# Down stage of a quantized feed-forward: more gelu kept on chip, three input buffers laid over the up stage's, first piece in parts, last tiles one by one

## The diff under test

The last 16 units of gelu (1024 tokens) stay on chip instead of 8. The down stage has three input buffers instead of four; they and one half of the bf16 buffer lie over the up stage's input buffers, the other half over the first layer's weights. The first three loads are issued within the up stage. The order of the chunks is changed so that the two that are kept (6 and 7) come third and sixth. The first piece is worked in parts of 1, 1 and 2 feature tiles; the last piece is multiplied token tile by token tile, with a semaphore for each. Lines that only pass names on are cut from the diff.

```diff
@@ constants
-KEPT = 8
+KEPT = 16
+IN_RING = 3
@@ stage_up
-        xs = sb("x_scaled", [P, NX, D], F32)
-        xq = sb("xq", [P, NQ, D], BF16)
-        xqT = sb("xqT", [P, 2, DC, S], BF16)
-        g = sb("gelu", [P, NG, S], F32)
+        xs, xq, xqT = k.x_scaled, k.xq, k.xqT
...
-        gelu = lambda u: g[:, u % NG] if u < STORED else k.kept[:, u - STORED]
-        RUNS = [(SPLIT, 1), (SPLIT + 1, 1), (SPLIT + 2, 2)] + [(u, 4) for u in range(SPLIT + 4, STORED, 4)] + [(u, 2) for u in range(STORED, UNITS - 2, 2)] + [(UNITS - 2, 1), (UNITS - 1, 1)]
+        RINGED = STORED + NG
+        slot = lambda u: u % NG if u < RINGED else u - STORED
+        gelu = lambda u: k.kept[:, slot(u)]
+        RUNS = [(SPLIT, 1), (SPLIT + 1, 1), (SPLIT + 2, 2)] + [(u, 4) for u in range(SPLIT + 4, RINGED, 4)] + [(u, 2) for u in range(RINGED, UNITS - 2, 2)] + [(UNITS - 2, 1), (UNITS - 1, 1)]
...
             for u in range(STORED):
                 sp.wait_ge(gelu_done, done("H", u))
                 sp.dma_start(d["G"][u // FC][u % FC], gelu(u)).then_inc(stored[u % NG], 16)
+            sp.wait_ge(quantized, TILES - PER)
+            sp.wait_ge(xq_turned, TILES)
+            sp.wait_ge(multiplied, done("H", FC * (TC - 1) - 1))
             for i in range(NG):
                 sp.wait_ge(stored[i], 16 * STORED // NG)
+            for at in range(IN_RING):
+                load_hidden(sp, d, k, at)
...
-                if NG <= i < STORED:
+                if NG <= i < RINGED:
                     act.wait_ge(top_step, run_of(i - NG) + 1)
                     act.wait_ge(stored[i % NG], 16 * (i // NG))
@@ new, ahead of stage_down
+CHUNKS = [0, 1, 6, 2, 3, 7, 4, 5]
+HQ = 4
+ORDER = [(n, q) for n in CHUNKS for q in range(FC // HQ)]
+LOADED = [o for o in ORDER if o[0] < 2 * B - 2]
+
+def load_hidden(sp, d, k, at):
+    n, q = LOADED[at]
+    sp.dma_start(k.g_in[:, at % IN_RING], d["G"][n // 2].rearrange("m p t -> p m t")[:, q * HQ:(q + 1) * HQ, (n % 2) * HALF:(n % 2 + 1) * HALF]).then_inc(k.g_loaded[at % IN_RING], 16)
@@ stage_down
-        NG = 4
-        g = sb("g_in", [P, NG, Q, HALF], F32)
-        hq = sb("hq", [P, 2, FC, HALF], BF16)
+        Q, NG = HQ, IN_RING
+        PARTS = [(0, 0, 1), (0, 1, 1), (0, 2, 2)] + [(c, q * Q, Q) for c in range(CH) for q in range(NQ) if c + q > 0]
+        last_part = lambda n, q: max(i for i, (c, m, _) in enumerate(PARTS) if (CHUNKS[c], m // Q) == (n, q))
...
-        CHUNKS = [CH - 2, 0, 1, 2, CH - 1, 3, 4, 5]
-        ORDER = [(n, q) for n in CHUNKS for q in ((2, 3, 0, 1) if n >= CH - 2 else range(NQ))]
-        LOADED = [o for o in ORDER if o[0] < CH - 2 or o[1] < NQ - 2]
...
-            for at, (n, q) in enumerate(LOADED):
-                if at >= NG:
-                    sp.wait_ge(quantized, ORDER.index(LOADED[at - NG]) + 1)
-                sp.dma_start(g[:, at % NG], ...).then_inc(g_in[at % NG], 16)
+            for at in range(NG, len(LOADED)):
+                sp.wait_ge(quantized, last_part(*LOADED[at - NG]) + 1)
+                load_hidden(sp, d, k, at)
...
             def finish(c, t):
-                if t == 0:
+                if c == CH - 1:
+                    dve.wait_ge(tile_multiplied, t + 1)
+                elif t == 0:
                     dve.wait_ge(multiplied, c + 1)
...
             clip(0)
-            for i in range(PIECES):
-                c, q = divmod(i, NQ)
+            for i, (c, m, _) in enumerate(PARTS):
                 if i == 0:
                     round_off(0)
-                if i + 1 < PIECES:
+                if i + 1 < len(PARTS):
                     clip(i + 1)
                 if i > 0:
                     round_off(i)
-                if c >= 1 and q == 1:
+                if c >= 1 and m == Q:
                     for t in range(4):
                         finish(c - 1, t)
...
+            def product(c, m, t):
+                return nc.tensor.matmul(banks[4 * (c % 2) + t][:], hq[c % 2][:, m, t * P:(t + 1) * P],
+                                        k.w_int[:, 1, m * D:(m + 1) * D], start=(m == 0), stop=(m == FC - 1))
+
+            for i, (c, first, many) in enumerate(PARTS):
+                pe.wait_ge(quantized, i + 1)
+                if first == 0 and c >= 2:
+                    pe.wait_ge(y_ready, 4 * (c - 1))
+                if i < len(PARTS) - 1:
+                    for m in range(first, first + many):
+                        for t in range(4):
+                            last = product(c, m, t)
+                    if first + many == FC:
+                        last.then_inc(multiplied, 1)
+                else:
                     for t in range(4):
+                        for m in range(first, first + many):
+                            last = product(c, m, t)
+                        last.then_inc(tile_multiplied, 1)
@@ build
         k.kept = sb("gelu_kept", [P, KEPT, S], F32)
+        space = sb("ffn_space", [P, 20 * D], F32)
+        k.x_scaled = space[:, 0:8 * D].rearrange("p (i e) -> p i e", e=D)
+        k.xq = space[:, 8 * D:9 * D].bitcast(BF16).rearrange("p (i e) -> p i e", e=D)
+        k.xqT = space[:, 9 * D:17 * D].bitcast(BF16).rearrange("p (i c t) -> p i c t", i=2, c=DC)
+        k.g_in = space[:, 0:12 * D].rearrange("p (i m t) -> p i m t", i=IN_RING, m=HQ)
+        k.hq = [k.w_int[:, 0].rearrange("p (m t) -> p m t", m=FC), space[:, 12 * D:20 * D].bitcast(BF16).rearrange("p (m t) -> p m t", m=FC)]
+        k.g_loaded = [ctx.enter_context(nc.semaphore(f"g_loaded{i}")) for i in range(IN_RING)]
```

More of the change, by code:

```diff
@@ L1226, in _ @@
                 dve.wait_ge(gelu_done, done(half, first + n - 1))
-                run = g[:, first:first + n, 0:HALF] if half == "A" else g[:, first:first + n, HALF:S]
+                run = k.kept[:, first:first + n, 0:HALF] if half == "A" else k.kept[:, first:first + n, HALF:S]
                 nc.vector.tensor_reduce(k.toph[:, r, 0:1], run, AX.XY, ALU.max)
@@ L1231, in _ @@
                 dve.wait_ge(gelu_done, done("H", first + n - 1))
-                run = g[:, first % NG:first % NG + n] if first < STORED else k.kept[:, first - STORED:first - STORED + n]
-                run = run.rearrange("p n t -> p (n t)")
+                run = k.kept[:, slot(first):slot(first) + n].rearrange("p n t -> p (n t)")
                 nc.vector.tensor_reduce(k.toph[:, r, 0:1], run, AX.X, ALU.max)
@@ L1362, in stage_down @@
         CH = 2 * B
-        Q = 4
+        Q, NG = HQ, IN_RING
         NQ = FC // Q
-        PIECES = CH * NQ
-        NG = 4
-        g = sb("g_in", [P, NG, Q, HALF], F32)
-        hq = sb("hq", [P, 2, FC, HALF], BF16)
+        PARTS = [(0, 0, 1), (0, 1, 1), (0, 2, 2)] + [(c, q * Q, Q) for c in range(CH) for q in range(NQ) if c + q > 0]
+        last_part = lambda n, q: max(i for i, (c, m, _) in enumerate(PARTS) if (CHUNKS[c], m // Q) == (n, q))
+        hq = k.hq
         gs = sb("gate_scale", [P, 1], F32)
@@ L1372, in stage_down @@
         turned, spread = banks[6][0:2, 0:P], banks[7][:, 0:2]
-        g_in = [sem(f"g_loaded{i}") for i in range(NG)]
-        CHUNKS = [CH - 2, 0, 1, 2, CH - 1, 3, 4, 5]
-        ORDER = [(n, q) for n in CHUNKS for q in ((2, 3, 0, 1) if n >= CH - 2 else range(NQ))]
-        assert KEPT == 2 * Q
-        LOADED = [o for o in ORDER if o[0] < CH - 2 or o[1] < NQ - 2]
+        assert KEPT == FC
         def piece(i):
-            n, q = ORDER[i]
+            c, m, many = PARTS[i]
+            n, q = CHUNKS[c], m // Q
             if (n, q) in LOADED:
                 at = LOADED.index((n, q))
-                return g[:, at % NG], at
-            return k.kept[:, (q - 2) * Q:(q - 1) * Q, (n % 2) * HALF:(n % 2 + 1) * HALF], None
+                return k.g_in[:, at % NG, m - q * Q:m - q * Q + many], at
+            return k.kept[:, m:m + many, (n % 2) * HALF:(n % 2 + 1) * HALF], None
         clipped, rounded, quantized = sem("h_clipped"), sem("h_rounded"), sem("h_quantized")
         multiplied, y_ready, gs_ready, y_stored = sem("down_multiplied"), sem("y_ready"), sem("gate_scale_ready"), sem("y_stored")
-        last_stored = sem("last_y_stored")
+        last_stored, tile_multiplied = sem("last_y_stored"), sem("last_tiles_multiplied")
         block = ctx.enter_context(nc.Block())
@@ L1393, in _ @@
         def _(sp):
-            for at, (n, q) in enumerate(LOADED):
-                if at >= NG:
-                    sp.wait_ge(quantized, ORDER.index(LOADED[at - NG]) + 1)
-                sp.dma_start(g[:, at % NG], d["G"][n // 2].rearrange("m p t -> p m t")[:, q * Q:(q + 1) * Q, (n % 2) * HALF:(n % 2 + 1) * HALF]).then_inc(g_in[at % NG], 16)
+            for at in range(NG, len(LOADED)):
+                sp.wait_ge(quantized, last_part(*LOADED[at - NG]) + 1)
+                load_hidden(sp, d, k, at)
             n = CHUNKS[-1]
@@ L1421, in clip @@
                 if at is not None:
-                    dve.wait_ge(g_in[at % NG], 16 * (at // NG + 1))
+                    dve.wait_ge(k.g_loaded[at % NG], 16 * (at // NG + 1))
```

(13 more changed lines are left out.)

## What the kernel has to compute

```python
def _affine_quantize(x):
    amin, amax = (jnp.min(x), jnp.max(x))
    scale = jnp.maximum((amax - amin) / 255.0, 1e-08)
    zp = jnp.clip(jnp.round(-amin / scale) + QMIN, QMIN, QMAX)
    q = jnp.clip(jnp.round(x / scale) + zp, QMIN, QMAX)
    return (q, scale, zp)
def _qlinear(x, W, b):
    xq, sx, zx = _affine_quantize(x)
    wq, sw = _sym_quantize(W)
    acc = jnp.einsum('bsh,oh->bso', xq - zx, wq)
    return acc * (sx * sw) + b
...
x = x + jnp.tanh(g_xattn[0]) * _L0_xattn_ref(_layernorm(x, axis=-1), ctx_1024, mask_BxS2_ik0, ...)
h = _qlinear(_layernorm(x), W1, b1)        # 512 -> 2048
h = jax.nn.gelu(h, approximate=False)
x = x + jnp.tanh(g_ffn[0]) * _qlinear(h, W2, b2)   # 2048 -> 512
```

## Baseline

| what | us |
|---|---|
| median of 3 runs (1514.73 to 1516.78) | 1515.57 |
| span of the profiled execution | 1512.8 |
| up stage's last products end, down stage begins | before 1360, 1374.5 |
| first and last of the down stage's products: start, end | 1383.1, 1507.5 |
| 28 loads of 1 MB in the down stage, median from issue to landing | 5.9 |
| PE idle for ACT ahead of the first of these products | 6.7 |
| four stores of 256 KB of the last chunk, median from issue to landing | 2.1 |

### Its profile

The page is one execution under the profiler, slowest core; times in us unless marked ns, Lnnn a source line. Parts: engine busy times, 40 slices in busy tenths (PEclk is TensorE's granted clock), DMA queues, the critical chain, the costliest instruction groups (busy, mean ns, idle before and its releaser), DMA issues. The chain is left out here.

```text
span 1512.8 us, 34312 instructions
## 1 busy us (share of the span) xinstructions
PE 1399.2 (92%) x14598; PEld 578.3 (38%) x14598; DVE 1262.4 (83%) x1313; ACT 898.5 (59%) x1050; POOL 906.9 (60%) x697
## 2 busy tenths in 40 slices
PE   5999999779999999999999999999989869974997
PEld 2444444323333333333333343333334334431443
DVE  5877777588898989898989898989738889998886
ACT  4333233147777777767777767777764878763453
POOL 6421111068888888888888888888865579900100
PEclk9999999999999999999999999999999979996999
DMA  9665565761253123312331233120028526545885
GB/s 306 203 217 185 173 204 170 188 168 41 57 144 86 45 60 89 85 51 54 89 86 49 55 89 85 43 62 19 16 89 292 197 111 269 232 167 195 291 307 208
DMA packets 126925, 207.11 MB, mean 137 GB/s; under 512 B 11956, under 2 KB 65204, under 8 KB 125248
## 3 DMA queue, kind: packets, MB, share of 16 engines
q1 hardware_dynamic: 117504, 186.68, 39.9%
q10 hardware_dynamic: 5856, 9.44, 1.9%
q0 software_dynamic: 3424, 8.95, 1.8%
HBM read 124.29 MB, written 72.35 MB: 130 GB/s over the span
## 5 line engine op out<-in xcount | busy, mean ns | idle before, releaser
L763 POOL TENSOR_TENSOR x<-x 128x512 f32<-128x512 f32 x512 | 662.3, 1308 | 137.3 <-ACT x L817 133.3
L852 DVE TENSOR_REDUCE row_max<-ring 128x1 f32<-128x1024 f32 x512 | 610.2, 1215 | 79.8 <-PE ring L662 76.7
L817 ACT ACTIVATE x<-ring 128x1024 f32<-128x1024 f32 x512 | 513.9, 1024 | 227.6 <-PE ring L724 226.0
L686 PE MATMUL o_acc<-x,v 128*32 128x512 f32 x2048 | 264.6, 592 | 3.2 <-ACT x L817 2.3
L724 PE MATMUL ring<-ffn_w_int 128*32 128x512 f16 x2560 | 194.7, 380 | 2.5 <-DVE row_max L852 0.3
L662 PE MATMUL ring<-ffn_w_int 128*32 128x512 f16 x2560 | 193.8, 379 | 0.5
L695 PE MATMUL sum_acc<-x,ones 128*32 128x512 f32 x1024 | 132.2, 592 | 1.4 <-POOL x L763 1.4
L662 PE MATMUL ring<-x 128*32 128x512 f16 x1536 | 118.9, 390 | 12.6 <-DVE row_max L852 8.4
L1474 PE MATMUL down<-ffn_w_int,hq 128*128 128x512 bf16 x512 | 115.1, 386 | 16.0 <-ACT hq L1460 16.0
L1262 PE MATMUL hid<-xqT,ffn_w_int 128*128 128x512 bf16 x512 | 118.5, 386 | 9.4 <-ACT xqT L1292 8.3
L724 PEld LDWEIGHTS ring<-ffn_w_int 128*32 128x32 f16 x2560 | 63.0, 96 | 152.7 <-DVE row_max L852 78.1
(11 more groups left out here) (208 smaller groups left out, 2058.6 us busy)
## 6 DMA issues: line engine op xcount, KB each, us to landing
scratch_G<-gelu SPq DMA_DIRECT2D x56, 512.0 KB, 2.6
g_in<-scratch_G SPq DMA_DIRECT2D x28, 1024.0 KB, 5.9
x<-in_ctxT SPq DMA_DIRECT2D x8, 1024.0 KB, 7.2
x<-in_x SPq DMA_DIRECT2D x8, 1024.0 KB, 8.9
v<-scratch_V SPq DMA_DIRECT2D x16, 512.0 KB, 7.8
scratch_V<-x SPq DMA_DIRECT2D x28, 256.0 KB, 3.1
out<-x POOLq DMA_DIRECT2D x7, 1024.0 KB, 7.5
ffn_w_int<-scratch_QH SPq DMA_DIRECT2D x20, 256.0 KB, 4.1
```

The source lines that it names most:

```text
L686: last = nc.tensor.matmul(oacc[h * DK:(h + 1) * DK], v[buf][:, kt, h * DK:(h + 1) * DK], prob[:, s % 2, h, part], tile_position=(0, h * DK ...
L763: nc.gpsimd.tensor_tensor(pair[:, s % 2, h], prob[:, s % 2, h, 0], prob[:, s % 2, h, 1], ALU.add).then_inc(pair_done, 1)
L817: nc.scalar.activation(prob[:, s % 2, h], ring[slot][:], ACT.Exp, scale=SM_SCALE).then_inc(exp_done, 1)
L852: nc.vector.tensor_reduce(mraw[:, i:i + 1], ring[slot][:], AX.XY, ALU.max).then_inc(max_done, 1)
```

## Expected

PE's products dominated the down stage before; with three buffers a piece takes 4.9 us, above PE's 3.55. Waits of 25 us against 17 saved make it 8 us slower, less a little for overlap: 1522 us, between 1513 and 1530.

## On the chip

Run time went up by 0.53%.

| | us | ratio to before, 95% interval |
|---|---|---|
| kernel before (4 runs beside the changed one) | 1516.17 | |
| changed kernel (4 runs) | 1524.12 | 1.0053 [1.0038, 1.0067] |

The changed kernel is 8 us slower. By the profiled executions the span went from 1512.8 to 1523.4 us; the two compare as follows.

The account below looks back on a forecast made before the run.

Parts of the forecast that it names:

- The turn: Down stage with three buffers: load, clip, round-off of the piece ahead and conversion take about 9.8 us, two pieces further on.
- The first pair of loaded chunks: Down stage: 5.3 us to the first free buffer, three times 9.8, then 7.1; ends after 42 us instead of 30.
- A later pair: Down stage: each later pair of loaded chunks takes 3 x 9.8 + 7.1 - 1.7 = 35 us instead of 28.4.
- Saved at the start, 3.4 us: Down stage start: the first product waits for a quarter piece's clip, round-off and ACT, 1.2 us instead of 4.7.
- Saved at the end, 2 us: Down stage end: finishing the last chunk tile by tile frees some 2 us, three of four finishes of 0.74 us.
- The 2.6 us of the slow first chunk go too: Down stage: at best the excess of the first 64 products goes, which took 16.81 us instead of 14.2.
- Waits, 25 us: Down stage: added waits of 12 us in the first pair of loaded chunks and 6.5 in each of two later pairs.
- 9.3 us of waits and 2.6 of slow clock in the kernel before: Down stage: later PE waits and the slow first chunk, counted at best as saved, within 17 us saved in all.
- Four loads of 32 disappear: Down stage: four of 32 input loads go away, and three are in place when the stage starts.
- With four buffers the loop hid under PE: Down stage before: the same loop goes three pieces further, 3.3 us a piece, under PE's 3.55.
- The way to the other side: Down stage: lighter DMA traffic makes loads about 4 us, the ring nearly keeps up with PE, time ends at 1510 us.
- The up stage was to keep its time: The stage ahead of the down stage: no change in its time was forecast.

## Review

### Why the prediction was right, and where it was off

The main cause, shown: the change cut the down stage's input buffers from four to three while the loop clips a piece ahead of rounding off the one before. A freed buffer was then loaded (5.0 us), clipped (1.35), the piece ahead rounded off (1.2 to 1.3) and converted (2.0), which freed the next; the trace has this turn at 9.5 to 9.9 us for two pieces (once 10.9, where a load queued behind another took 6.3), and PE needs 7.1 for them. With three buffers alone put into the kernel before, the time went from 1515.9 to 1535.5 us; with the look-ahead alone taken out of the changed kernel it went from 1524.1 to 1506.5. With a fourth buffer given back to the changed kernel from the third chunk on, it was 1512.5, by the ratios 9 us less.

Point by point:

- The turn was predicted as 9.8 us for two pieces; it was 9.5 to 9.9, but for the one of 10.9.
- The first pair of loaded chunks was to end 42 us after the first clip; the first clip began at 1380.88 and the products of the pair ended at 1422.9, 42.0 us. Its steps held too: the first buffer was free after 5.8 us (5.3 foreseen), three turns took 9.5, 9.7 and 9.9, the last products 7.1. A later pair was to take 35 us from first product to last; they took 34.2 and 34.4 us.
- "Saved at the start, 3.4 us" was over-sized: 2.9. A quarter piece took 1.9 us from its clip to the first product, not 1.2, since a quarter of the elements takes more than a quarter of the time: the first clip lasted 0.56 us, against 1.35 for four times as much.
- "Saved at the end, 2 us": the tail went from 5.3 to 3.2 us.
- "The 2.6 us of the slow first chunk go too": as a forecast of the clock this failed; as a term of the sum it held. The clock was slow again: in both kernels the granted clock was about 0.50 (1.2 GHz) in the first 5 to 6 us of products, and in the changed one the first two runs of 8 products took 3.59 and 2.68 us instead of 1.77 each, so 2.7 us. But there the turns of the buffers set the pace: from 1380.9 to 1415.8 us the chain of waits holds no product. The 32 products from 1503.47, which a second fall of the clock made 1.7 us longer, are off it too (start, duration, what):

```profile
1387.93 2.01 ACT ffn_w_int L1470
1389.94 0.02 issue
1389.96 6.31 DMA ffn_space<-scratch_G
...
1400.89 4.96 DMA ffn_space<-scratch_G
...
1415.76 7.09 PE down L1477 x32
...
1503.44 4.98 DMA ffn_space<-scratch_G
...
1513.08 7.09 PE down L1477 x32
```

- "Waits, 25 us" was the wrong name for the term. It was worked out as what the pairs take over PE's own 113.6 us at the full clock, and of that 137.4 - 113.6 = 23.8 us came, so it was over-sized by 1. PE waited for only 20.0 of it; the slow clock filled another 4.4 us, 2.7 and 1.7, in which it would otherwise have waited. (These are 24.4 us; the last 0.6 lies in the modelled ends of the matmuls.)
- What this was set against, 9.3 us of waits and 2.6 of slow clock in the kernel before, was over-sized by as much: 124.4 - 113.6 = 10.8 us, not 11.9. So the stretch of products was to grow by 25 - 11.9 = 13.1 us and grew by 13.0. That it came so near is in part luck, since the two misses of 1 us took each other off.
- "Four loads of 32 disappear" was a miscount: there were 28 loads for 32 pieces, now 24. The sum did not use it.
- "With four buffers the loop hid under PE" held for most of it: without the look-ahead the kernel before took 5 us less (1508.8 against 1513.9), and its waits for loads vanished, so the look-ahead had its price with four buffers too. The turn foreseen for it left two things out that stand in its chain of waits: a finish of 2.6 us behind each load there, and longer loads. Three of the five took 7.0, 6.4 and 5.7 us, with 0.70 MB moving on the queue of the output stores meanwhile, and the other two 5.2 and 5.0 us, with 0.07 and 0.08 MB. That the stores made them longer was not tested by a run.
- The way to the other side, loads of 4 us under lighter traffic, did not come: the traffic of the stage fell by a quarter, from 274 to 208 GB/s, and the median load from 5.9 to 5.2 us, but the shortest load in the chain of waits was 4.96 us in both kernels.
- The up stage was to keep its time, and took 157.5 us before and 157.7 after.

Where the 5 us go is seen in a load of the changed kernel that was alone, issued at 1503.44, with the 5.1 us from 1503.4 cut in 40 slices (digits: busy tenths of the DMA engines; below them GB/s):

```profile
DMA  0000000099300118999999999999999999610099
GB/s 0 0 0 0 0 0 0 0 112 129 16 0 0 16 48 273 418 353 434 418 369 434 369 466 386 386 434 369 466 386 402 434 369 450 257 32 0 0 353 386
```

For some 1.8 us hardly anything moves. Then the load runs at about 400 GB/s, at which 1 MB takes 2.6 us, and its bytes end some 4.6 us after its issue; DVE goes on at 1508.45, 0.4 us later. So about half of the 5 us is spent without bytes of this load, and no kernel here, at whatever traffic, had a load under 4.9 us in its chain of waits. The Trainium skill, "DMA: Bandwidth & Descriptors", section "Anatomy of one DMA — SWDGE (gpsimd) path", gives a fixed cost of about 2.0 us plus bytes over 436 GB/s for DMAs issued by GpSimd, by which a load of 1 MB would be an estimated 4.4 us. The loads here were issued by SP, and in the chain of the changed kernel all but the queued one of 6.3 us took 4.96 to 5.3 us; the measurement decides.

### What to carry over

When buffers are taken from a ring, walk its loop once in the order of the instructions: load, every step up to the one that frees a buffer, and count how many pieces further that is; then divide. A loop that works ahead by one piece keeps one buffer more occupied, so it needs one more for the same reach: here the change to three buffers cost 8 us with the look-ahead, and without it the changed kernel was 9 us faster than the kernel before. Some 5 of these 9 us the kernel before gains too when its look-ahead is taken out, so the change itself was worth about 4. The Trainium skill says in "Perfetto Trace Analysis", section "Optimization Strategy", that the same gap repeating on the engine that should be saturated can mean too little SBUF for the next tile; the trace of the changed kernel agrees: waits of PE of 2.5 to 2.9 us come back three times, each in a turn of 9.6 to 9.9 us. Taking the look-ahead out, which removed 13.5 of the 20.0 us of waits with the same three buffers, adds that the order of the instructions can be the remedy.

### What the runs showed of the hardware

TensorE's clock was at its lower level in the first products of the stage, and in the middle of the stage it fell after some waits of PE and not after others. Windows of the changed kernel (us; busy us and count of PE, PEld, DVE, ACT, POOL; granted clock; DMA share; GB/s):

```profile
1382.70:1388.00 5.30, 4.91 (x12) 1.49 (x13) 5.19 (x6) 1.94 (x4) 0.00 (x0) 0.50 0.08 6
...
1454.60:1457.60 3.00, 2.91 (x14) 1.39 (x15) 3.00 (x5) 2.03 (x2) 0.00 (x0) 1.00 0.52 152
1464.30:1467.30 3.00, 2.95 (x14) 1.39 (x15) 3.00 (x4) 2.10 (x2) 0.00 (x0) 1.00 0.64 192
1503.40:1506.40 3.00, 2.93 (x9) 1.16 (x10) 3.00 (x5) 2.02 (x2) 0.00 (x0) 0.66 0.63 154
```

Two windows of the kernel before with three buffers:

```profile
1419.90:1422.90 3.00, 3.00 (x11) 1.19 (x12) 3.00 (x5) 2.00 (x1) 0.00 (x0) 0.72 0.62 168
1482.90:1485.90 3.00, 3.00 (x8) 1.07 (x9) 1.03 (x1) 1.94 (x1) 0.00 (x0) 0.50 0.63 197
```

The runs at 1454.7 and 1464.4 stood behind waits of 2.53 and 2.58 us and had the full clock (2.4 GHz). The one at 1503.5 stood behind a wait of 2.85 us, was granted 0.66 over its first 3 us, and took 8.77 us for 32 products instead of 7.08. In the kernel before with three buffers a run behind a wait of 2.62 us took 7.08; one behind 2.51 us took 8.77, with 0.72 granted over its first 3 us, and one behind 2.67 us took 8.62, with 0.50. So the length of the wait doesn't tell the cases apart: 2.53, 2.58 and 2.62 us kept the full clock, 2.51 did not; what does stays open. A run of 32 products took 1.5 to 1.7 us longer after a fall. In the changed kernel this cost no time, because PE would have waited for the next piece anyway: the next run began at 1513.08, right behind the conversion that it needed, 0.8 us after the slow run had ended.
